# The last token sums of a transformer block with experts: eight buffers, two queues, and the addition on TensorE

### Which function is being tuned?

```python
combine = (gw[:, :, None] * jax.nn.one_hot(top_i, E, dtype=xf.dtype)).sum(axis=1)   # two experts a token
out = jnp.zeros_like(xf)
for e in range(E):
    h = jax.nn.gelu(xf @ w1[e] + b1[e], approximate=False)
    out = out + combine[:, e:e + 1] * (h @ w2[e] + b2[e])
shared = jax.nn.gelu(xf @ ws1 + bs1, approximate=False) @ ws2 + bs2
...
x = x + gb * (out + shared)
```

### What was edited?

The eight strips of the second half get a pair of buffers each (`end_y`): five are the old `cy` pairs, three lie in `w1`, the expert weights, which nothing reads any more then. The sync engine loads the first result of each strip, and ScalarE's queue the second; stores alternate between the two queues, and no load of a strip waits for a store of these eight. The addition of the two results is done by TensorE, as two matmuls with the identity into one PSUM accumulator (three accumulators in turn); VectorE scales it out of PSUM and adds `x1`. The first half's strips are summed as before.

```diff
+        end_y = [cy[u % RC] if u < RC else [three(w1[:, 2 * (u - RC) + k, :], SC) for k in range(2)] for u in range(HS)]
...
+        end_in, end_stored = sems("end_in", HS), sem("end_stored")
...
+        both_acc = [ps[:, 4 + j, :] for j in range(3)]
...
+        def load_end(engine, k):
+
+            for j in range(RY):
+                engine.wait_ge(y_sent[j], sent_of(j, ALL))
+            for u in range(HS):
+                if u < RC:
+                    engine.wait_ge(stored[u], 16 * ((HS - u + RC - 1) // RC))
+                n, c = (HS + u) // 2, chunks(HS + u)
+                engine.dma_start(end_y[u][k], tokens[k, n, :, c, :]).then_inc(end_in[u], 16)
+
+        def store_end(engine, us):
+            for u in us:
+                engine.wait_ge(sum_v, u + 1)
+                n, c = (HS + u) // 2, chunks(HS + u)
+                engine.dma_start(out_dram[n, :, c, :], end_y[u][0]).then_inc(end_stored, 16)
...
-            for u in range(HS, HS + RC):
-                load_results(u)
-            for u in range(HS, STRIPS):
-                store(u)
-                if u + RC < STRIPS:
-                    load_results(u + RC)
+            load_end(sp, 0)
+            store_end(sp, range(0, HS, 2))
...
+            def sum_both(u):
+                pe.wait_ge(end_in[u], 32)
+                need(pe, cgated_v, u - 2)
+                for k in range(2):
+                    last = nc.tensor.matmul(both_acc[u % 3], ident[:, :], end_y[u][k].rearrange("p c e -> p (c e)"),
+                                            start=k == 0, stop=k == 1)
+                last.then_inc(both_mm, 1)
...
             expert_downs(ALL - 1)
+            for u in range(HS):
+                sum_both(u)
...
+            load_end(act, 1)
+            store_end(act, range(1, HS, 2))
...
             def sum_up(u):
-                n, b = u // 2, u % RC
-                both = cy[b][0]
-                dve.wait_ge(cy_in[b], 32 * (u // RC) + 32)
-                tt(both, both, cy[b][1], ALU.add).then_inc(both_v, 1)
-                dve.wait_ge(both_v, u - HS + 1)
-                tt(both, both, rows[:, 1, n:n + 1, :].to_broadcast([P, SC, E]), ALU.mult).then_inc(cgated_v, 1)
-                dve.wait_ge(cgated_v, u - HS + 1)
-                tt(both, both, x1[:, n, chunks(u), :], ALU.add).then_inc(sum_v, 1)
+                n, here = (HS + u) // 2, end_y[u][0]
+                dve.wait_ge(both_mm, u + 1)
+                tt(here, three(both_acc[u % 3], SC), rows[:, 1, n:n + 1, :].to_broadcast([P, SC, E]), ALU.mult).then_inc(cgated_v, 1)
+                dve.wait_ge(cgated_v, u + 1)
+                tt(here, here, x1[:, n, chunks(HS + u), :], ALU.add).then_inc(sum_v, 1)
```

More of the change, by code:

```diff
@@ L669, in feed @@
         cy_in, stored = sems("cy_in", RC), sems("stored", RC)
-        both_p, cgated_p, sum_p, both_v, cgated_v, sum_v = (
-            sem("both_p"), sem("cgated_p"), sem("sum_p"), sem("both_v"), sem("cgated_v"), sem("sum_v"))
+        end_in, end_stored = sems("end_in", HS), sem("end_stored")
+        both_p, cgated_p, sum_p, both_mm, cgated_v, sum_v = (
+            sem("both_p"), sem("cgated_p"), sem("sum_p"), sem("both_mm"), sem("cgated_v"), sem("sum_v"))
         o_acc, p_acc, t_acc = ps[:, 0, :], ps[:, 1, :], ps[:, 2, :]
@@ L730, in load_results @@
                     sp.wait_ge(shared_v, STRIPS)
-                if u % HS == 0:
                     for j in range(RY):
-                        sp.wait_ge(y_sent[j], sent_of(j, (u // HS + 1) * BLOCKS))
+                        sp.wait_ge(y_sent[j], sent_of(j, BLOCKS))
                 need(sp, stored[b], 16 * (u // RC))
@@ L739, in store @@
                 b = u % RC
-                sp.wait_ge(sum_p, min(u + 1, HS))
-                need(sp, sum_v, u + 1 - HS)
+                sp.wait_ge(sum_p, u + 1)
                 sp.dma_start(out_dram[u // 2, :, chunks(u), :], cy[b][0]).then_inc(stored[b], 16)
@@ L767, in _ @@
                     store(sum_after[m - 3])
-            for u in range(HS, HS + RC):
-                load_results(u)
-            for u in range(HS, STRIPS):
-                store(u)
-                if u + RC < STRIPS:
-                    load_results(u + RC)
+            load_end(sp, 0)
+            store_end(sp, range(0, HS, 2))
             for b in range(RC):
-                sp.wait_ge(stored[b], (STRIPS - b + RC - 1) // RC * 16)
+                sp.wait_ge(stored[b], (HS - b + RC - 1) // RC * 16)
+            sp.wait_ge(end_stored, HS * 16)
         @block.gpsimd
```

### Where does the old version spend its time?

How to read it: one execution, slowest core, us unless ns; L and a number is a source line. 1 busy time by engine, 2 the same in 40 slices (tenths; PEclk the granted TensorE clock), 3 DMA queues, 4 the chain that set the end, 5 groups by cost and what they waited for, 6 DMA issues and landing times.

```text
span 934.8 us, 16075 instructions
## 1 busy us (share of the span) xinstructions
PE 808.9 (87%) x5241; PEld 713.3 (76%) x5241; DVE 664.9 (71%) x1311; ACT 386.2 (41%) x790; POOL 629.2 (67%) x400
## 2 busy tenths in 40 slices
PE   4898999999999999377798798999999799899940
PEld 3687888888888888376486567999998798899940
DVE  4379998989898989765654464555655567877745
ACT  4413142332414110265647543556555455565510
POOL 1969597979797975500067772777777766878850
PEclk9999999999999999699999989999999889999985
DMA  4880101101010300154031122444444365565636
GB/s 173 242 261 0 46 1 46 41 5 46 0 45 0 113 1 22 44 172 169 1 112 51 52 78 74 130 124 151 152 130 128 95 207 161 157 215 163 220 102 207
DMA packets 73436, 96.70 MB, mean 103 GB/s; under 512 B 26432, under 2 KB 47696, under 8 KB 73232
## 3 DMA queue, kind: packets, MB, share of 16 engines
q1 hardware_dynamic: 64272, 77.00, 26.9%
q0 software_dynamic: 9088, 18.76, 5.7%
HBM read 58.20 MB, written 37.52 MB: 102 GB/s over the span
## 4 chain that ended last, share of the span: by engine, by line
PE 35%; DVE 8%; ACT 5%; issue 4%; DMA 3%; POOL 3%; DVEq 0%; SPq 0%; POOLq 0%; ACTq 0%
PE ps L909 11%; PE ps L877 5%; PE ps L869 4%; PE ps L898 4%; PE ps L900 3%; PE ps L899 3%; ACT feed_space L981 2%; POOL results_scratch L796 2%; PE ps L886 2%; DMA out<-feed_space 1%; DVE w_low L1183 1%; PE ps L858 1%; PE ps L839 1%; DMA feed_space<-results_scratch 1%; ACT L990 1%
## 5 line engine op out<-in xcount | busy, mean ns | idle before, releaser
L221 POOL TENSOR_TENSOR attend_qk_prod<-attend_qkv 128x2048 f32<-128x2048 f32 x64 | 235.5, 3708 | 67.3 <-ACT attend_qkv L295 67.3
L552 PE MATMUL ps<-attend_qk_prod,ident 128*128 128x256 f32 x1024 | 230.4, 383 | 0.0
L552 PEld LDWEIGHTS ps<-attend_qk_prod,ident 128*128 128x128 f32 x1024 | 195.8, 192 | 29.4
L788 POOL DMA_INDIRECT slots_scratch<-feed_h_rows,feed_slot x128 | 127.7, 998 | 120.1 <-DVE feed_slot L1167 81.8
L796 POOL DMA_INDIRECT results_scratch<-feed_space,feed_row x156 | 157.1, 1007 | 72.5 <-issue 39.9
L1011 ACT ACTIVATE feed_space<-ps,b 128x256 f32<-128x256 f32 x312 | 122.8, 475 | 148.3 <-PE ps L900 148.2
L898 PE MATMUL ps<-feed_x_high,w_high 128*128 128x256 f32 x312 | 96.6, 310 | 17.5 <-DVE w_low L1183 12.6
L421 DVE TENSOR_REDUCE attend_sums<-attend_pv_prod_dve 128x128 f32<-128x2048 f32 x48 | 107.7, 2269 | 0.0
L414 DVE TENSOR_TENSOR attend_pv_prod_dve<-ps,attend_qkv 128x2048 f32<-128x2048 f32 x48 | 107.1, 2258 | 0.0
L909 PE MATMUL ps<-feed_w,feed_space 128*128 128x128 f32 x768 | 93.9, 276 | 0.0
L909 PEld LDWEIGHTS ps<-feed_w,feed_space 128*128 128x128 f32 x768 | 90.2, 193 | 0.0
(11 more groups left out here) (162 smaller groups left out, 1372.7 us busy)
## 6 DMA issues: line engine op xcount, KB each, us to landing
feed_w<-in_w_parts SPq DMA_DIRECT2D x48, 256.0 KB
slots_scratch<-attend_blank SPq DMA_DIRECT2D x13, 780.0 KB, 10.9
feed_ex<-slots_scratch SPq DMA_DIRECT2D x78, 130.0 KB
feed_space<-results_scratch SPq DMA_DIRECT2D x32, 256.0 KB, 3.6
mod_rows<-in_w_parts SPq DMA_DIRECT2D x30, 256.0 KB, 2.8
attend_x<-in_x SPq DMA_DIRECT2D x8, 512.0 KB, 4.3
o_scratch<-attend_out SPq DMA_DIRECT2D x8, 512.0 KB, 3.3
merged<-in_x SPq DMA_DIRECT2D x8, 512.0 KB, 3.6
```

Of the source, the lines that this page charges most:

```text
L221: nc.gpsimd.tensor_tensor(qk_prod[c % QK_RING][:, :, :, :], q.unsqueeze(3).to_broadcast([P, D, H, H]), kk.unsqueeze(2).to_broadcast([P, D, ...
L552: last = nc.tensor.matmul(score[g][:, j, :], ident[:, :], flat(qk_prod[c % QK_RING][:, d, :, :]), start=d == 0, stop=d == D - 1)
L788: nc.gpsimd.indirect_dma_start(scr["slots"], bass.IndirectOffsetOnAxis(ap=slot[h][:, k, t:t + 1], axis=0), h2_rows[h][:, t, :], None).then ...
```

### What were the times without the change?

| | |
|---|---|
| median of 3 runs | 935.18 us (931.39 to 936.86) |
| the profiled execution: its time | 936.64 us |
| its span | 934.8 us |
| mean granted TensorE clock | 0.954 |
| TensorE busy | 808.9 us (87%) |
| VectorE busy | 664.9 us (71%) |
| GpSimd busy | 629.2 us (67%) |
| ScalarE busy | 386.2 us (41%) |
| HBM read, written | 58.20 MB, 37.52 MB |

### Faster or slower?

Faster: a run takes 0.52% less time than it did.

The kernel after took 929.66 us (median of 16 executions, 923.17 to 937.35), the kernel before 934.59 us on the same chip (16 executions, 928.18 to 936.86). The ratio is 0.9948, with a 95% interval of 0.9931 to 0.9966: about 4.9 us faster. One disturbed execution of after, the one at 937.35 us, is left out of the ratio.

A forecast was written before the change was run, and what follows sets the result against it. TensorE's additions were taken to bound the kernel's end: first pair 908.3, eight strips 15.7, slow clock 2, last VectorE operations 1.4, last store 2.5, giving a span of 929.9 us, about 930.3 in the metric, range 926 to 936.

The forecast's parts named there:

- With eight buffers no load waits for a store, and the loads land a strip every 1.6 us, by about 919.5 us.: Loads of the last eight strips: 4.2 MB at 237 and 320 GB/s, landing by about 919.5 us without waiting for stores.
- The additions on TensorE become the narrowest step.: Last eight strips: four matmul records, 1.97 us a strip on TensorE, 15.7 us for eight; VectorE needs 1.4 us a strip.
- TensorE starts at half clock, which costs some 2 us.: Start of the last eight strips' additions: TensorE, idle before, runs 3.4 us at half clock, some 2 us lost.
- VectorE's last two operations add 1.4 us and the last store 2.5.: End of the kernel, behind TensorE's last addition: two VectorE operations of 0.69 us, 1.4 us, then a store of 2.5 us.
- The first pair lands at 908.3 us.: Start of the last eight strips: the first pair of results, under way at 905.3 us, has landed by 908.3 us.
- It would let the kernel end near 925: End of the kernel, counting loads alone: a strip every 1.6 us, landed by about 919.5 us, end near 925.
- The way to the other side: Last eight strips: TensorE stays at half clock throughout, 3.9 us a strip, 31.4 for eight, kernel about 944 us; called unlikely.

### Why was the prediction right?

Predicted was 930.3 us, in a range of 926 to 936, with even chances of a gain over 0.5%; measured were 929.66 us and a ratio of 0.9948. The mechanism that it named is the one that the runs show. That the time fits this closely is in part luck: counted from the first load of the last eight strips, it forecast 25.0 us to the end (929.9 less 904.9), and the profile has 23.8, but in that profile the stretch also begins 1.7 us later. The medians gained 4.9 us, as forecast, and the stretches of the two profiles differ by 6.1; whether the stretch itself or its start makes up for the rest is not shown.

The main cause: the loads of the last eight strips no longer wait for stores. Before, the last three strips were loaded into pairs of buffers that had to be stored first, so that three stores, of 6.09, 3.74 and 3.71 us, stood in the chain one after another, and a load of 3.89 us behind them. With eight pairs of buffers, and so all sixteen loads issued ahead of the stores, but one queue and the addition on VectorE as before, the stretch from the first of these loads to the end, called the tail here, fell from 29.9 to 23.5 us and the kernel took 929.15 us, ratio 0.9935 (0.9911 to 0.9959). That is the whole gain. With two queues and five pairs it took 936.01 us, ratio 1.0015 (0.9996 to 1.0034), and its chain still ran from store to store. What the prediction didn't name is that the stores waited too: the queue stood at a load that waited for a store's landing, and the stores of the second and third strip, ready at 912.90 and 915.44 us, were issued at 917.48 and 922.13. Whether five pairs with each store issued at once would have done as well is not shown.

- "With eight buffers no load waits for a store, and the loads land a strip every 1.6 us, by about 919.5 us." Right. In the kernel after the last pair landed 15.1 us after the first load was issued (forecast 14.6). It is so for two reasons that offset one another. What the prediction took as the rate, 237 and 320 GB/s, wasn't a limit: one queue with all sixteen loads issued carried 394 GB/s, loads and stores together. And it counted no stores beside the loads, while 327 GB/s over 15.1 us are 4.9 MB, of which the loads are 4.2.
- "The additions on TensorE become the narrowest step." Right: TensorE works through the tail for 16.22 us without a gap. A strip takes 1.72 us at full clock (12 records in 5.31 us, one every 0.43), not the 1.97 read from eight records in 3.93 us: by that pace that row holds 0.16 us in which the last record finishes, and about 0.35 us of waits. This term was 2.0 us too large for eight strips.
- "TensorE starts at half clock, which costs some 2 us." Right in kind: the granted clock was 0.50 after 9.3 us of idleness and stayed there for the first 4.4 us of work. Eight strips took 16.2 us instead of 13.7; 2.2 of the 2.5 us are the 4.4 us at half speed, and 0.16 the end of the last record. The prediction had read 3.4 us at half clock, which is 1.7 us lost, and taken some 2. The Trainium skill, in "TensorE: Matmul & The Clock Gate", section "What's actually happening", holds that the clock is halved by default and activity releases it; this trace agrees, with 0.50 after idleness and 1.00 after 4.4 us of additions. When matmuls without use kept it at 1.00, the kernel took 926.91 us, and the additions 15.0 us: 1.2 us came back, and the loads then held TensorE up for 0.72 us.
- "VectorE's last two operations add 1.4 us and the last store 2.5." Right, 1.4 and 2.5. The Trainium skill, in "VectorE: DVE Perf Modes", section "The TRN2 errata — SBUF-src ops pay a fixed extra latency per instruction", gives (N + 151) / 0.96 ns for a float32 addition of two tensors, 691 ns for 512 elements. The trace of the kernel after agrees, with a mean of 692 ns for the addition of `x1`, and 691 for the scaling, whose first operand comes from PSUM.
- "The first pair lands at 908.3 us." It landed at 910.2, 1.9 us later. Of that 1.7 us is the start of the tail, which varies between executions, and only 0.25 the load itself (3.56 us from issue to landing instead of 3.31). This and the strip that was reckoned too slow (with the clock, 17.7 us for what took 16.2) nearly cancel in the sum of 929.9 us for a span of 930.4.
- "It would let the kernel end near 925", said of the loads alone, was a tail of 20 us and left out that VectorE needs 2.06 us a strip when it adds too, 16.5 us for eight. So the prediction makes the move to TensorE look like a loss of 5 us. It is one of 1.3: with the addition back on VectorE the tail was 22.5 us instead of 23.8, and the kernel took 927.24 us (one profile each; the ratios 0.9913 and 0.9948 have intervals that overlap). With the addition moved and nothing else changed the tail was 31.8 us, and the ratio 1.0012 (0.9988 to 1.0035).
- The way to the other side, TensorE at half clock for the whole tail, didn't come about, as forecast, since it had work throughout. It is real, though: with five pairs of buffers TensorE waited 1.3 to 2.6 us for each of the last three pairs, and the last two of them took 3.12 and 3.50 us for what the first had done in 1.98.

What of the gain belongs to the second queue is small: with eight pairs and the addition on VectorE, two queues had a tail of 22.5 us and one queue 23.5. The Trainium skill, in "DMA: Bandwidth & Descriptors", section "Issuing engines are not separate DMA queues", says that a second issuing engine saves only the time of issuing. The traces agree: one queue needed 8.4 us to issue sixteen loads, two needed 3.9, while the rate over five microseconds reached 394 GB/s on one queue, and 393 on two in the kernel after. The timed ratios of these two kernels, 0.9935 and 0.9913, have intervals that overlap, so this one microsecond rests on one profile of each.

### What carries over to other kernels?

When there are a few buffers fewer than pieces and a load waits for a store, the landings of stores can stand in series: here they made up 15.7 us of the chain, 7.0, 4.7 and 4.1 from the issue of one store to that of the next or of the last load, and the landing of that load came on top. Look in the chain for stores behind one another before adding queues, see whether a store that is ready stands behind a waiting load on its queue, and look for space that has gone dead by then, as the expert weights had here. Don't give a step to an idle TensorE because it is idle: count its work at the clock that it is granted there, and count what has to stand behind it; here one operation of 0.7 us on VectorE became 1.98 us at full clock and 3.50 at half where it stood by itself, and 1.72 at full clock in a row. Where a profile's start of a stretch varies by more than the effect, compare the stretch by its own length, and take the pace of a matmul from rows without waits.

### What was not expected of the hardware?

One queue carried as much as two once enough loads had been issued (394 GB/s over five microseconds, against 320 in the kernel before, which issued ten loads and then a store). The Trainium skill, in "DMA: Bandwidth & Descriptors", section "Where 436 GB/s comes from", has about 358 GB/s as the share of a core in HBM and 435 as the ceiling of the fabric; these runs, with one core at work, went above the first and, over five microseconds, stayed below the second, with 394 GB/s for loads and stores between DRAM and SBUF together.

TensorE's clock fell within the tail, after short waits. In the kernel with five pairs and the addition on TensorE it was granted 1.00 while TensorE waited 1.40 and then 2.58 us with 1.98 us of work between, and fell within 922 to 923 us, when TensorE had been at work again since 921.51:

```profile
922.00:923.00 1.00, 1.00 (x3) 0.48 (x2) 0.00 (x0) 0.00 (x0) 0.00 (x0) 0.61 0.00 0
923.00:924.00 1.00, 1.00 (x2) 0.05 (x1) 0.00 (x0) 0.00 (x0) 0.00 (x0) 0.50 0.59 199
```

It stayed at 0.50 through the next wait of 1.33 us and nearly all of the last strip. A kernel can so pay half clock for single pieces, although no wait is long.
